# Two-layer graph attention kernel: tile 3's mirrored score blocks one block later, and the residual x added in DRAM

## The edit

Three things are changed. `mirror(3)` now stands behind the second contraction block of `project(0, 0)`, where all three mirrors stood behind the first. The output of each graph is first set to x by a transfer of SyncE from DRAM to DRAM, and the tile `x_sb` and its loads are gone. In layer 1 ScalarE rectifies `z` in place (`rectify`), and GpSimd issues a transfer of each tile that adds it to the output in DRAM (`add_to_x`); VectorE's `add_x` and SyncE's stores are gone. In the last step `add_to_x` of tiles 0 and 1 is issued behind `close_tile(2)` and `close_tile(3)`, and that of tiles 2 and 3 behind them. A memset of `rstd` at the start, which gave `out_stored` its first count, is gone too.

```diff
-        x_sb = sb("x", [P, TILES, dim])
+        w_stage = sb("w_stage", [P, 3 * dim])

...
-        w_stages = [flat(e_sb, 0, 3 * dim), flat(z, 0, 3 * dim)] + [flat(x_sb, 0, 3 * dim)] * (1 + KB)
+        w_stages = [flat(e_sb, 0, 3 * dim), flat(z, 0, 3 * dim)] + [w_stage[:, :]] * (1 + KB)

...
-                    sp.dma_start(x_sb[:, :, :], rows(x, 0)).then_inc(x_loaded, 16)
+                    for g in range(2):
+                        sp.dma_start(out[g], x[g]).then_inc(x_in_out[g], 16)

...
                         if g == 0:
                             sp.wait_ge(ht_lo_done, LEAD_T + at(it, s, 2 * KB, N_H))
                             load_xt(next_b)
-                    for t in range(TILES):
-                        sp.wait_ge(final_done, it * (2 * TILES) + (TILES * g + t + 1))
-                        sp.dma_start(rows(out, it * 2 + g)[:, t, :], z[:, t, :]).then_inc(out_stored, 16)
-                    if not last or g == 0:
-                        sp.dma_start(x_sb[:, :, :], rows(x, it * 2 + (1 + g))).then_inc(x_loaded, 16)
+                    if not last:
+                        sp.wait_ge(out_stored, it * (2 * 16 * TILES) + 16 * TILES * (g + 1))
+                        sp.dma_start(out[it * 2 + (2 + g)], x[it * 2 + (2 + g)]).then_inc(x_in_out[g], 16)
 
             all_pairs(pair)
-            sp.wait_ge(out_stored, 16 * (n_graphs * TILES + 1))
+            sp.wait_ge(out_stored, 16 * n_graphs * TILES)
 
 
         @block.tensor
...
                     for t in range(1, TILES):
                         beside(t)
                 project(0, 0, range(0, 1))
-                for t in MIRROR_ORDER:
+                for t in MIRROR_ORDER[:2]:
                     mirror(t)
-                project(0, 0, range(1, KB))
+                project(0, 0, range(1, 2))
+                mirror(MIRROR_ORDER[2])
+                project(0, 0, range(2, KB))
                 for what in ORDERS[s][1:]:
                     if what[0] == "P":
                         project(*what[1:])
...
                     act.wait_ge(ht_f32_done, at(it, s, db + 1, N_HT))
                     act.activation(ht_hi[parity][:, db, :], ht_f32[:, db, :], ACT.Copy).then_inc(ht_hi_done, 1)
 
+                def rectify(t):
+                    act.wait_ge(affine_done, at(*closed, t + 1, N_E))
+                    act.activation(z[:, t, :], z[:, t, :], ACT.Relu).then_inc(final_done, 1)
+
+                closed = (it, 2) if s == 3 else (it - 1, 3)
+                rectified = s == 3 or (s == 0 and not first)
                 copy_off(0)
                 if layer == 0:
                     exp(0)
                 copy_off(1)
                 if s in (1, 2):
                     normalise(s - 1, range(0, 2))
+                if rectified:
+                    rectify(0)
+                    rectify(1)
                 copy_off(2)
                 if s in (1, 2):
                     normalise(s - 1, range(2, TILES))
+                if rectified:
+                    rectify(2)
+                    rectify(3)
                 copy_off(3)
                 if layer == 0:
                     round_e(0)
...
                     round_w(KB)
                 if first and s == 1:
                     round_w(KB + 2)
+                if final:
+                    closed = (it, s)
+                    for t in range(TILES):
+                        rectify(t)
 
             all_pairs(lambda it, first, last: [step(it, s, first, last) for s in range(STEPS)])
 
...
                     dve.scalar_tensor_tensor(out=z[:, t, :], in0=z[:, t, :], scalar=rstd[:, t:t + 1],
                                              in1=beta[:, :], op0=ALU.mult,
                                              op1=ALU.add).then_inc(affine_done, 1)
-
-                def add_x(t):
-                    if t == 0:
-                        dve.wait_ge(x_loaded, it * 32 + (16 * g + 16))
-                    dve.wait_ge(affine_done, at(it, s, t + 1, N_E))
-                    dve.scalar_tensor_tensor(out=z[:, t, :], in0=z[:, t, :], scalar=0.0,
-                                             in1=x_sb[:, t, :], op0=ALU.max,
-                                             op1=ALU.add).then_inc(final_done, 1)
 
                 def finish(i):
                     if i == 0:
...
                     pool.tensor_tensor(var_eps[:, cols], mv[:, cols, 1], den_eps[:, cols], ALU.add).then_inc(var_done, 1)
                     rstd_of(cols, i + 1)
 
+                def add_to_x(t):
+                    pool.wait_ge(final_done, it * (2 * TILES) + (TILES * g + t + 1))
+                    if t == 0:
+                        pool.wait_ge(x_in_out[g], it * 16 + 16)
+                    pool.dma_start(rows(out, it * 2 + g)[:, t, :], z[:, t, :],
+                                   accum_op=ALU.add).then_inc(out_stored, 16)
+
                 if final:
                     triangles(2)
                     close_tile(0)
                     triangles(3)
                     for i in range(1, TILES):
                         close_tile(i)
+                        if i > 1:
+                            add_to_x(i - 2)
+                    add_to_x(TILES - 2)
+                    add_to_x(TILES - 1)
                     return
                 triangles(2)
                 triangles(3)
...
                 if s in (1, 3) and not last:
                     x_centre(it * 2 + (2 if s == 1 else 3))
                 rstd_of(slice(0, TILES), 1)
+                if s >= 2:
+                    for t in range(TILES):
+                        add_to_x(t)
 
             all_pairs(lambda it, first, last: [step(it, s, first, last) for s in range(STEPS)])
 
...
```

More of the change, by code:

```diff
@@ L225, in build_digcn @@
         xt_scaled = sem("xt_scaled")
-        x_loaded = sem("x_loaded")
+        x_in_out = [sem(f"x_in_out_{g}") for g in "ab"]
         adj_loaded = [sem(f"adj_loaded_{g}") for g in "ab"]
@@ L620, in normalise @@
                         act.wait_ge(shift_done, at(it, before, 1, N_SHIFT))
-                        if before == 0:
-                            act.wait_ge(out_stored, it * 128 + 16)
+                        if before == 0 and not first:
+                            act.wait_ge(out_stored, it * 128)
                     for t in tiles:
@@ L847, in centre @@
                     if i == 0 and s == 3:
-                        dve.wait_ge(out_stored, it * 128 + 16 * (1 + TILES))
+                        dve.wait_ge(out_stored, it * 128 + 16 * TILES)
                     if i == 0 and first and s == 2:
@@ L963, in step @@
                             affine(i - 1)
-                            add_x(i - 1)
                         dve.wait_ge(aggr_done, at(it, s, i + 1, FOUR))
@@ L968, in step @@
                     affine(TILES - 1)
-                    add_x(TILES - 1)
                     return
@@ L995, in step @@
                     affine(t)
-                    if t > 0:
-                        add_x(t - 1)
-                add_x(TILES - 1)
             all_pairs(lambda it, first, last: [step(it, s, first, last) for s in range(STEPS)])
@@ L1014, in _ @@
                                base=0, pattern=[[1, P]], channel_multiplier=-1).then_inc(consts, 1)
-            pool.memset(rstd[:, :], 0.0).then_inc(out_stored, 16)
             def x_rstd_of(graph):
@@ L1043, in step @@
                 final = last and s == STEPS - 1
+                g = s % 2
                 def set_ones():
```

## What the kernel has to compute

```
h = relu(layernorm(x))
for each of 2 layers:
    u = h @ h.T / sqrt(384)
    a = softmax(u) * adj;  attn = a / (a.sum(-1) + 1e-10)
    hl, hs, hr = h @ Wl.T + bl, h @ Ws.T + bs, h @ Wr.T + br
    ctx = (attn * upper) @ hl + diag(attn) * hs + (attn * lower) @ hr
    h = relu((ctx - mean) / sqrt(var + 1e-12) * g + beta)
out = x + h
```

## Baseline

| what | before |
|---|---|
| median of 3 runs | 1175.84 us (1175.69 to 1175.85) |
| the profiled execution, its own time | 1176.23 us |
| its span | 1174.5 us |
| TensorE (PE) busy | 1161.3 us, 99% |
| weight loads (PEld) busy | 1068.6 us, 91% |
| VectorE (DVE) busy | 867.6 us, 74% |
| ScalarE (ACT) busy | 487.8 us, 42% |
| GpSimd (POOL) busy | 545.9 us, 46% |
| chain that ended last | PE 97%, DVE 2% |
| mean granted TensorE clock | 0.997 |
| store of one tile of `z` (192 KB, 64 of them) | 1.9 us from issue to landing, median |
| DMA | 80.46 MB, mean 69 GB/s |

### One profiled run, no edit

How to read it: one execution, slowest core, us unless ns; L and a number is a source line. 1 busy time by engine, 2 the same in 40 slices (tenths; PEclk the granted TensorE clock), 3 DMA queues, 4 the chain that set the end, 5 groups by cost and what they waited for, 6 DMA issues and landing times.

```text
span 1174.5 us, 16984 instructions
## 1 busy us (share of the span) xinstructions
PE 1161.3 (99%) x6161; PEld 1068.6 (91%) x6161; DVE 867.6 (74%) x2064; ACT 487.8 (42%) x985; POOL 545.9 (46%) x573
## 2 busy tenths in 40 slices
PE   8999999999999999999999999999999999999997
PEld 6999999999999999999999999999999999999996
DVE  6777976678766887758777587776877668775677
ACT  4346423364333543435434443344433453335432
POOL 3674353643535445344454345443454434643336
PEclk9999999999999999999999999999999999999998
DMA  7421312013121131211212112221222113110010
GB/s 246 160 57 63 117 54 81 19 54 117 54 82 35 38 117 55 82 37 54 101 54 81 36 63 91 61 75 36 86 68 81 55 37 111 43 54 1 1 54 28
DMA packets 43475, 80.46 MB, mean 69 GB/s; under 512 B 6912, under 2 KB 24832, under 8 KB 43392
## 3 DMA queue, kind: packets, MB, share of 16 engines
q1 hardware_dynamic: 43104, 78.98, 20.4%
q10 hardware_dynamic: 288, 0.39, 0.1%
HBM read 66.72 MB, written 12.64 MB: 68 GB/s over the span
## 4 chain that ended last, share of the span: by engine, by line
PE 97%; DVE 2%; issue 0%; ACT 0%; DMA 0%; POOL 0%; DVEq 0%
PE u_ps L379 17%; PE u_ps L381 17%; PE u_ps L380 17%; PE rot_ps L381 14%; PE rot_ps L380 14%; PE rot_ps L379 14%; PE u_ps L471 2%; PE rot_ps L478 2%; PE rot_ps L487 1%; DMA x_norm<-x_dram 0%; DVE xt_sb L759 0%; DVE proj L877 0%; DVE stats L883 0%; DVE z L857 0%; DVE op_lo L831 0%
## 5 line engine op out<-in xcount | busy, mean ns | idle before, releaser
L379 PE MATMUL rot_ps<-op_hi 128*128 128x384 f32 (+1 forms) x864 | 309.1, 358 | 0.0
L381 PE MATMUL rot_ps<-op_hi,op_lo 128*128 128x384 f32 (+1 forms) x864 | 305.8, 354 | 0.0
L380 PE MATMUL rot_ps<-op_lo,op_hi 128*128 128x384 f32 (+1 forms) x864 | 305.4, 353 | 0.0
L819 DVE TENSOR_TENSOR proj<-rot_ps,bias 128x384 f32<-128x384 f32 (+1 forms) x288 | 170.8, 598 | 84.5 <-PE rot_ps L381 84.5
L576 ACT ACTIVATE u_off<-u_ps 128x128 f32<-128x128 f32 (+1 forms) x128 | 42.3, 332 | 424.2 <-PE u_ps L381 424.2
L1051 POOL TENSOR_TENSOR hw_lo<-proj,hw_hi 128x384 fp32r<-128x384 f32 x64 | 65.2, 1018 | 283.0 <-ACT hw_hi L604 282.1
L1056 POOL TENSOR_TENSOR hw_lo<-proj,hw_hi 128x768 fp32r<-128x768 f32 x96 | 157.9, 1652 | 52.1 <-ACT hw_hi L610 52.1
L380 PEld LDWEIGHTS rot_ps<-op_lo,op_hi 128*128 128x128 f32 x864 | 162.4, 188 | 13.0
L379 PEld LDWEIGHTS rot_ps<-op_hi 128*128 128x128 f32 x864 | 162.3, 188 | 12.9
L381 PEld LDWEIGHTS rot_ps<-op_hi,op_lo 128*128 128x128 f32 x864 | 162.1, 188 | 11.4
L1068 POOL TENSOR_TENSOR dg<-et_hi,tri 128x256 fp32r<-128x256 f32 x128 | 95.6, 747 | 129.6 <-PE u_ps L381 129.5
(11 more groups left out here) (92 smaller groups left out, 2122.1 us busy)
## 6 DMA issues: line engine op xcount, KB each, us to landing
x<-x_dram SPq DMA_DIRECT2D x16, 768.0 KB, 4.5
out_dram<-z SPq DMA_DIRECT2D x64, 192.0 KB, 1.9
x_norm<-x_dram SPq DMA_DIRECT2D x15, 768.0 KB, 4.3
xt_sb<-x_t_dram SPq DMA_DIRECT2D x15, 768.0 KB, 4.6
adj_a<-adj_t_dram SPq DMA_DIRECT2D x8, 1024.0 KB, 5.2
adj_b<-adj_t_dram SPq DMA_DIRECT2D x8, 1024.0 KB, 5.1
x_norm<-rows_dram SPq DMA_DIRECT2D x15, 512.0 KB, 3.7
x<-w_t_dram SPq DMA_DIRECT2D x4, 576.0 KB, 6.3
```

Source lines behind the costliest of these rows:

```text
L379: pe.matmul(dst, a_hi, b_hi, start=first and m == 0, stop=False)
L380: pe.matmul(dst[:, 0:b_lo.shape[1]], a_hi, b_lo, start=False, stop=False)
L381: done = pe.matmul(dst, a_lo, b_hi, start=False, stop=last and m == n - 1)
L819: dve.tensor_tensor(blocks(proj[:, t, 0:W_COLS], which), blocks(bank(it, s, "P", t, k)[:, 0:count * P], slice(0, count)), blocks(bias[:, l ...
```

## Timing with the edit

About level: a run takes 0.21% more time than it did.

| | before | after |
|---|---|---|
| median | 1175.80 us (1175.67 to 1176.57, 13 runs) | 1178.26 us (1177.97 to 1178.78, 13 runs) |
| ratio of after to before | | 1.0021, 95% interval 1.0012 to 1.0029 |
| span of the profiled execution | 1174.5 us | 1176.6 us |
| time of the profiled execution | 1176.23 us | 1178.31 us |
| TensorE busy | 1161.3 us | 1157.7 us |

The kernel became 2.5 us slower. TensorE's stream became 4.3 us shorter, where 4.7 had been forecast, and the end grew by more than twice what was forecast.

The account below looks back on a forecast made before the run. TensorE was taken to bound the kernel, so only its waits and what stands before and behind its stream count: 1175.84 - 4.7 (mirrors) + 3.0 (end) = 1174.1 us, range 1171.0 to 1178.0.

Parts of the forecast that it names:

- What bounds the kernel: Whole span: TensorE, busy 1161.3 of 1174.5 us; removing VectorE's 64 additions of x gives nothing except in the last step.
- The mirrors' gain: TensorE's wait ahead of tile 3's mirrors: 0.15 us in each of 31 steps, 4.7 us less, splitting free.
- The delay of the last affine by an issue between GpSimd's small operations: End of kernel: a transfer issue between GpSimd's small operations of tiles 2 and 3 delays the last affine up to 1 us.
- Issue and landing of the last adding transfer: End of kernel: GpSimd's issue about 1 us over SyncE's, landing about 1 us later than the plain store's 1.9 us.
- together about 3 us more: End of kernel: rectification, GpSimd's issue, delayed last affine and later landing of the adding transfer, summed to about 3 us more.
- The strongest way to the other side: GpSimd's 64 issues and adding transfers each cost more; end grows 8 us, time 1179 us; slower by over 0.2%: chance 0.15.

## Review

### Why the prediction was wrong

The main cause of the measured outcome: the change saves 4.05 us in the stream of TensorE and costs 6.4 us behind its last product, where 3 us had been reckoned. There adding transfers are issued and land later than plain stores (3.7 us), and behind the last landing the program still waits for GpSimd to drain its queue (2.5 us). With the mirrors' move alone the kernel took 1171.85 us, with all the rest of the change alone 1182.30 us, against 1175.9 us of the kernel before; -4.05 + 6.40 is 2.35 us, and the whole became 2.46 us slower.

- **What bounds the kernel.** It was said that TensorE does, and that VectorE's 64 additions of x cost nothing beside it except in the last step. This held. VectorE lost 28.5 us of busy time (867.6 to 839.1), but with those additions gone and the mirrors in their old place TensorE's weight loads still sat idle for 5.2 us ahead of the mirrors, and from the first projection product of the first step to the last product of the kernel 1144.82 us passed, against 1145.00 before.
- **The mirrors' gain.** It was said that tile 3's mirrors wait for VectorE for 0.15 us in each of 31 steps, 4.7 us, and that splitting them is free. The mechanism held, with a somewhat smaller size. (The views name no engine for this wait; that it was for VectorE is read from the program, where `mirror` waits for `beside_freed`, from the times, since tile 3's weight load came 0.12 us behind the end of VectorE's copy, and from the wait being gone once the mirrors stood later.) The last step's first unit (nine projection products) with its mirrors took 2.38 us from its first product to the next unit's (1139.08 to 1141.46) and takes 2.23 (1134.73 to 1136.96). In the first step, which never waited, it took 2.24 us before and after, so the split costs nothing. From the first unit of the first step to the last product there are 4.25 us less (1145.00 to 1140.75), 0.137 us for each of 31 steps. With the mirrors put back in the kernel that has the adding transfers the time rose by 4.04 us (1178.26 to 1182.30), as much as the move had given alone. The products at both ends of these stretches, in the kernel before:

```profile
21.27 0.34 PE L379 MATMUL rot_ps<-op_hi 128*128 128x384 f32 x1
...
1139.08 0.33 PE L379 MATMUL rot_ps<-op_hi 128*128 128x384 f32 x1
...
1141.46 0.33 PE L379 MATMUL rot_ps<-op_hi 128*128 128x384 f32 x1
...
1166.27 0.34 PE L381 MATMUL u_ps<-hw_hi,dg 128*128 128x386 f32 x1
```

And in the kernel after:

```profile
21.05 0.34 PE L378 MATMUL rot_ps<-op_hi 128*128 128x384 f32 x1
...
1134.73 0.33 PE L378 MATMUL rot_ps<-op_hi 128*128 128x384 f32 x1
...
1161.80 0.34 PE L380 MATMUL u_ps<-hw_hi,dg 128*128 128x386 f32 x1
```

- **The delay of the last affine by an issue between GpSimd's small operations.** It was put at up to 1 us. The end of the last affine is 5.74 us behind the start of the last product now and was 5.33 before: 0.4 us. With plain transfers issued by GpSimd at the same places it was 5.09 us, so what the longer issues cost there, 0.65 us, is set off in part by VectorE's additions being gone.
- **Issue and landing of the last adding transfer.** This was put at 1 us each over SyncE's, 2 us together, and is mis-sized. From the last affine's end to the landing that SyncE sees there were 2.5 us (1171.60 to 1174.1) and are 6.2 (1167.54 to 1173.7): 3.7 us more. With GpSimd issuing plain transfers in place of adding ones the same stretch took 3.0 us (1167.00 to 1170.0). So a plain transfer by GpSimd costs 0.5 us more than SyncE's store (with ScalarE's rectification in place of VectorE's addition, which take 0.52 and 0.56 us), and the adding 3.2: an issue of 1.06 us against 0.54, a landing of 4.6 us against 2.3, and four of them closer together than they are carried out, so that the last one lands 5.3 us after its issue. The DMA engines are busy up to 1172.5 us, at less than half the rate at which SyncE's stores moved (up to 351 GB/s in slices of 0.42 us), as stretches of the kernel after show (the share comes out above 1 in some, so it is a rough figure; columns: stretch, its length, busy times of the five engines, granted clock, share of the DMA engines, GB/s):

```profile
1169.50:1170.00 0.50, 0.00 (x0) 0.00 (x0) 0.00 (x0) 0.00 (x0) 0.08 (x1) 0.50 1.07 163
1170.00:1170.50 0.50, 0.00 (x0) 0.00 (x0) 0.00 (x0) 0.00 (x0) 0.00 (x0) 0.50 1.10 132
...
1172.00:1172.50 0.50, 0.00 (x0) 0.00 (x0) 0.00 (x0) 0.00 (x0) 0.00 (x0) 0.50 0.90 151
1172.50:1173.00 0.50, 0.00 (x0) 0.00 (x0) 0.00 (x0) 0.00 (x0) 0.00 (x0) 0.50 0.41 71
```

- **What the prediction left out: GpSimd's closing drain.** The span used to end 0.4 us behind the last landing and ends 2.9 us behind it now: 2.5 us more, for which the sum had no term. GpSimd drains its queue for 8.0 us where it took 0.97, from 1168.4 to 1176.4 us, and the program waits for it. The drain grows with the number of transfers that GpSimd issued in the whole program: 0.98 us with none, 1.16 with 2, 3.61 with 32, 5.86 with 64 plain ones, 5.90 with 60 adding ones, which is about 0.08 us for each. With the last graph stored by SyncE and the other 60 transfers kept, the kernel took 1173.32 us: the drain of 5.9 us then reaches only 1.6 us past the last landing, and that is what is left over the mirrors alone.

The forecast was 1174.1 us, faster, in a range up to 1178.0; 1178.26 us were measured, slower. The step that failed is the term "together about 3 us more" for the end. It took the last issue and landing as 2 us where they were 3.7, and had nothing for the closing drain, 2.5: 0.4 + 3.7 + 2.5 = 6.6 us by the traces, 6.4 us by the run with the transfers alone. The strongest way to the other side was said to be an end that grows by 8 us through GpSimd's issues and adding transfers, to 1179 us. It had the right place, and its time is near the measured one, but the drain was not in it either. The ledger of the two spans closes: 4.47 us earlier at the last product, then 0.4, 3.7 and 2.5 us, gives +2.1 us, and the spans are 1174.5 and 1176.6. Of the 4.47 us, 0.22 lie ahead of the first projection product (21.27 to 21.05 us). That place also varies where the start of the kernel is untouched: with the mirrors' move alone the product stood at 20.94 us.

The Trainium skill has a price for such a transfer on the page "DMA: Bandwidth & Descriptors", section "Anatomy of one DMA — SWDGE (gpsimd) path": 2.0 us plus the bytes over 436 GB/s. For 192 KB that is 2.45 us, an estimate from that page, and the plain transfers of GpSimd, which landed in 2.3 us, agree with it; the adding ones took 4.6 us, and there the measurement decides. The same page, section "SWDGE vs HWDGE vs iDMA", says that a transfer which accumulates can be issued by GpSimd alone, so the change could not have kept the adding and SyncE's queue both; no run here tried it.

What stays open: the drain was 8.0 us with four adding transfers in flight or just issued, 2.1 us longer than with as many plain ones. It does not first wait for them and then do the 5.9 us that it took with 60: it ended 2.7 us behind the last landing (1173.7 to 1176.4). Whether it waits for them at some point on its way, or works on them longer, no run tells. The number of packets is not what counts: 64 plain transfers were 4096 packets of this queue and the 64 adding ones of the changed kernel 9216, 144 each, and still 60 adding ones, with 8640 packets, and 64 plain ones gave the same drain. The queue's rows of the kernel after, of the one with plain transfers and of the one with 60 adding ones (packets, MB, share of 16 engines):

```profile
q0 software_dynamic: 9216, 12.59, 7.9%
q0 software_dynamic: 4096, 12.59, 2.9%
q0 software_dynamic: 8640, 11.80, 7.4%
```

That it is the number of transfers and not their bytes rests on little: all but two of them carried 192 KB each, and only the two loads of 1.5 KB, which lengthened the drain by 0.18 us, speak against the bytes. The 0.08 us per transfer is a line through five drains; what GpSimd does in that time the traces do not show.

### What to carry to other kernels

Where a kernel ends in transfers, the issue and landing of the last ones are paid in full: keep those plain and on SyncE (here 4.9 us for one graph of sixteen). Earlier transfers of GpSimd cost the stream nothing here, but each lengthens the closing drain: 60 of them left 1.5 us at the end, 32 left none. Read the closing part of the program too, since an engine that issued transfers may hold the end after all data has landed. A short stall that returns in each step, like the 0.15 us ahead of the mirrors, is worth a reordering: 31 of them were 4 us, and the split of a group of transposes cost nothing.

### What the runs showed of the hardware

- The closing drain of GpSimd's queue grew by about 0.08 us for each transfer that it had issued, plain or adding, at the start, in the first half or all along: 0.98, 1.16, 3.61, 5.90 and 5.86 us for 0, 2, 32, 60 adding and 64 plain transfers. With 64 adding ones, the last four of them just issued, it was 7.98 us, and 8.06 in the kernel with the mirrors in their old place.
- An adding transfer of 192 KB into DRAM took twice the landing of a plain one from the same engine (4.6 against 2.3 us) and twice the issue (1.06 against 0.54 us).
- Sixty such transfers beside a stream of matmuls, with 15 copies of 768 KB from DRAM to DRAM, did not slow that stream: from the first projection product to the last product it took 1140.80 us with them and 1140.75 us with the mirrors' move alone.
